# An unrolled recurrence whose expert matmuls are laid out by a planner at 2,048 columns a slot

### Which function is being tuned?

```python
def cell(h, x):                       # 256 sequential steps
    gi = x @ W_ih + b_ih
    gh = h @ W_hh + b_hh
    r = sigmoid(i_r + h_r); z = sigmoid(i_z + h_z)
    n = tanh(i_n + r * h_n)
    return (1 - z) * n + z * h
gate, up = split(bitlinear(hs, w_gate, norm_gate))   # 704 wide each
x = x + bitlinear(gate * sigmoid(gate) * up, w_down, norm_down)
xc = causal_conv_4(x, cond)
scores = softmax(xc @ gate_w.T)
combine = top6(scores), normalized
out = sum_e combine[:, e] * (silu(xc @ g_e.T) * (xc @ u_e.T)) @ w2_e.T   # 16 experts, 176 wide
out = out + the same form with the shared weights, 352 wide
x = x + out
```

### What does the change do?

All slots are written out; there is no loop. A planner (`expert_plan`) hands each slot 2,048 columns less those of the attention layer, filled with pieces of three matmuls of 256 columns (`gu`), two of 256 (`o`) or two of 256 (`c`), the output side three chunks behind. A block opens 8 slots earlier (slot 88, 152, 216, 280). `xc`, `xc_hi` and `xc_lo` have two buffers, so that a block may open while the one before still runs. Odd tiles run the attention layer over fewer slots (`CLOSE`). The result is added into `x1` in place; the copies `x1b` and `yt` are gone. The matmuls of `WARM` and `FIRST_WARM` are gone; 11 and 6 of 512 columns stand before the recurrence, and 14 of 512 in slot 87. The recurrent weights and the biases are loaded through ScalarE's queue, and the vector work of the start is reordered.

```diff
+Tile = namedtuple("Tile", "ht stat amax mag q qt unit sg gt v sq mx k2 mag2 q2 q2t down x1t conv halo")
+CLOSE = Tile(0, 0, 1, 3, 4, 5, (6, 8, 10), 0, 0, 1, 1, 2, 12, 14, 15, 16, 17, 18, (19, 20, 21, 22), 23)
+WIDE = Tile(1, 2, 3, 5, 6, 7, (8, 11, 14), 1, 1, 2, 3, 4, 18, 21, 22, 23, 24, 25, (26, 27, 28, 29), 30)
+TILE_AT = [CLOSE if n % 2 else WIDE for n in range(TILES)]
...
-M_OUT = ((7, 8, 8), (6, 6, 7), (6, 7, 8), (7, 8, 9))
-WARM = {0: 3, 1: 4, 58: 4, 59: 4, 60: 3, 61: 5, 62: 5, 63: 5}
-FIRST_WARM = {29: 6, 30: 12, 31: 12}
-M_RESULT, M_KEEP = 6, 7
...
-def start(j):
-    return 2 + (9 * j) // 4
-def at_slot(q, after, B, lo=0):
-    slot = [start(j) + (after if isinstance(after, int) else after[j % 4]) for j in range(NF)]
-    last = [(j, B - 1) for j in range(lo, NF) if slot[j] == q + 2 * STEPS and not (isinstance(B, int) and B == 0)]
-    return last + [(j, B) for j in range(lo, NF) if slot[j] == q and not (isinstance(B, int) and B >= BLOCKS)]
...
+BLOCK_AT = [STEPS * (2 * B + 2) + 24 for B in range(BLOCKS)]
+NR = NF - NSH
+CHUNKS = BLOCKS * NF
+PACE, BURST, FILL = 2048, 14, 512
+WARM, READY = 11, 6
...
+def attn_columns(t):
+    cols = 0
+    for n in range(TILES):
+        w, s = TILE_AT[n], t - STEPS * (n + 1)
+        cols += 512 * ((s == w.ht) + (s == w.x1t)) + 256 * (s == w.qt) + 768 * (s == w.q2t) + FC * D * (s == w.down)
+        cols += sum(4 * size for u, (_, size) in enumerate(UNITS) if s == w.unit[u])
+    return cols
...
+def expert_plan():
+    pe, at = {}, {name: {} for name in ("sig", "t", "t2", "a", "split", "result")}
+    gu = [Piece("gu", c, part) for c in range(CHUNKS) for part in range(4)]
+    outs = [Piece("o", c, part) for c in range(CHUNKS) for part in range(3)]
+    pairs = [NF * B + NSH + 2 * p for B in range(BLOCKS) for p in range(NR // 2)]
+    load, u_at = {}, {}
+    def vector(name, c, first):
+        t = max([first, *at[name].values()])
+        while load.get(t, 0) > 1 or load.get(t, 0) + attn_vector(t) > 2:
+            t += 1
+        load[t] = load.get(t, 0) + 1
+        at[name][c] = t
+        return t
+    t, credit = BLOCK_AT[0], 0
+    while outs:
+        credit += PACE - attn_columns(t)
+        todo = pe.setdefault(t, [])
+        if pairs and pairs[0] + 1 in u_at and t >= u_at[pairs[0]] + 2 and t >= BLOCK_AT[pairs[0] // NF] + R_CT + 1:
+            c = pairs[0]
+            if c % NF == NSH or at["a"].get(c - 1, t) < t:
+                pairs.pop(0)
+                todo.append(Piece("c", c, 0))
+                credit -= 512
+                for d in range(2):
+                    at["split"][c + d] = vector("a", c + d, max(t, at["t2"][c + d])) + 1
+        while True:
+            o, g = outs[0] if outs else None, gu[0] if gu else None
+            if o and not t >= at["split"].get(o.chunk, t) + (2 if o.part == 2 else 1):
+                o = None
+            if o and o.chunk % NF == 0 and o.part == 0 and o.chunk and not t > at["result"][o.chunk // NF - 1]:
+                o = None
+            if g and not (t >= BLOCK_AT[g.chunk // NF] and (g.chunk < 2 or t > at["t2"].get(g.chunk - 2, t))):
+                g = None
+            pick = o if o and (not g or 4 * (3 * o.chunk + o.part) < 3 * (4 * (g.chunk - LAG) + g.part)) else g or o
+            if not pick or credit < (256 if pick.kind == "o" else 384):
+                break
+            credit -= 512 if pick.kind == "o" else 768
+            (outs if pick.kind == "o" else gu).pop(0)
+            todo.append(pick)
+            c = pick.chunk
+            if pick.kind == "gu" and pick.part == 3:
+                u_at[c], at["sig"][c] = t, t + 1
+                vector("t2", c, vector("t", c, t + 1))
+                if c % NF < NSH:
+                    at["split"][c] = at["t2"][c] + 1
+            if pick.kind == "o" and pick.part == 2 and c % NF == NF - 1:
+                at["result"][c // NF] = t
+        credit = min(credit, 512)
+        t += 1
+    return pe, {name: {t: [c for c in slots if slots[c] == t] for t in set(slots.values())} for name, slots in at.items()}
+LAG = 3
+PE_AT, CHUNKS_AT = expert_plan()
+SLOTS = max(CHUNKS_AT["result"]) + 1
...
-        x1, x1b, yt = sb("x1", [P, 2, D], F32), sb("x1b", [P, 2, D], F32), sb("yt", [P, 2, D], F32)
+        x1 = sb("x1", [P, 4, D], F32)
         x1T = sb("x1T", [P, NC, HALO + 2 * P], F32)
-        xc = sb("xc", [P, NC, BLOCK], F32)
         tap = sb("tap", [P, NC, P], F32)
-        xc_hi, xc_lo = sb("xc_hi", [P, NC, BLOCK], F32R), sb("xc_lo", [P, NC, BLOCK], F32R)
+        xc_hi = sb("xc_hi", [P, 2, NC, BLOCK], F32R)
...
-        def program(e, gru, rest):
-            def half(i, par, prep=None, with_gru=True, attn=True, moe=True):
-                m = 2 * i + par
-                for s in range(STEPS):
-                    if with_gru:
-                        gru(m, par, s)
-                    B, q = (i - 1, s) if par else (i - 2, STEPS + s)
-                    rest(s, prep, m - 1 if attn else None, 1 - par, B if moe else None, q)
-            half(0, 0, prep=0, attn=False, moe=False)
-            half(0, 1, prep=1, moe=False)
-            half(1, 0, prep=2, moe=False)
-            half(1, 1)
-            with e.Fori(2, TILES // 2) as i:
-                half(i, 0)
-                half(i, 1)
-            half(TILES // 2, 0, with_gru=False)
-            half(TILES // 2, 1, with_gru=False, attn=False)
-            half(TILES // 2 + 1, 0, with_gru=False, attn=False)
-            for q in range(M_RESULT + 1):
-                rest(q, None, None, 0, BLOCKS, q)
-        def prep_piece(prep, s):
-            return PREP_AT.index(STEPS * prep + s) if prep is not None and STEPS * prep + s in PREP_AT else None
-        def gi_piece(prep, s):
-            k = -1 if prep is None else STEPS * prep + s - GI_AT
+        def program(gru, rest):
+            for t in range(SLOTS):
+                if t < T:
+                    gru(t)
+                rest(t)
...
-            e.dma_start(whf[:, :, :], w_hh).then_inc(S["ld_whh"], 16)
-            e.dma_start(cond[:, :, :], condT).then_inc(S["ld_whh"], 16)
-            e.dma_start(bias[:, 0, :], b_ih).then_inc(S["ld_whh"], 16)
-            e.dma_start(bias[:, 1, :], b_hh).then_inc(S["ld_whh"], 16)
+            e.dma_start(cond[:, :, :], condT).then_inc(S["ld_bias"], 16)
...
+            for _ in range(WARM):
+                e.matmul(bA[:, :], zer[:, 0:P], zer[:, :], start=True, stop=True)
...
+            def burst():
+                e.wait_ge(S["gi_ev"], 6 * GROUPS)
+                for _ in range(BURST):
+                    e.matmul(bO[:, 0:FILL], whh_hi[:, 0, 0:P], whh_hi[:, 0, 0:FILL], start=True, stop=True)
...
-            def keep_warm(count):
-                for _ in range(count):
-                    e.matmul(bM[1][:, 0:256], identb[:, :], tg[:, 0, 0:256], start=True, stop=True)
...
+            def experts(piece):
+                kind, c, part = piece
+                B, j, f = c // NF, c % NF, ORDER[c % NF]
+                if kind == "gu":
+                    g, xb = part // 2, B % 2
+                    if j == 0 and part == 0:
+                        e.wait_ge(S["xhi_act"], B + 1)
+                        if B == 0:
                             e.wait_ge(S["prep_lo"], PREP)
+                    if j == 0 and part == 1:
+                        e.wait_ge(S["xlo_pool"], B + 1)
+                    if part == 0 and c >= 2:
+                        e.wait_ge(S["m_t2"], c - 1)
+                    terms = [(wt, xp, k) for wt, xp in ((w13_hi, xc_hi), (w13_lo, xc_hi), (w13_hi, xc_lo)) for k in range(NC)]
+                    for i in range(3 * (part % 2), 3 * (part % 2) + 3):
+                        wt, xp, k = terms[i]
+                        mm = e.matmul(bM[c % 2][:, 256 * g:256 * g + 256], wt[:, f, g, k, :], xp[:, xb, k, :],
+                                      start=(i == 0), stop=(i == 5))
+                    if part % 2:
+                        mm.then_inc(S["m_u" if g else "m_g"], 1)
+                if kind == "c":
+                    if j == NSH:
+                        e.wait_ge(S["r_cT_act"], B + 1)
+                    if routed(c) > 0:
+                        e.wait_ge(S["m_a"], routed(c))
+                    for d in range(2):
+                        mm = e.matmul(bC[:, 256 * d:256 * d + 256], selb[:, (j + d - NSH) * P:(j + d - NSH + 1) * P], cT[:, :],
+                                      start=True, stop=True)
+                    mm.then_inc(S["m_c"], 1)
+                if kind == "o":
+                    if part == 0:
+                        if j == 0 and B > 0:
+                            e.wait_ge(S["y_done"], B)
+                        e.wait_ge(S["m_hi"], c + 1)
+                    if part == 2:
+                        e.wait_ge(S["m_lo"], c + 1)
+                    for t in range(2):
+                        mm = e.matmul(bO[:, t * D:(t + 1) * D], (act_hi, act_hi, act_lo)[part][:, c % 2, t * P:(t + 1) * P],
```

(198 more changed lines are left out.)

490 lines of the change are left out of this document (177 added, 313 removed).

### Where does the old version spend its time?

One profiled execution on the slowest core, in us unless ns is written; L12 is line 12 of the kernel. 1 busy time (PEld: TensorE's weight loads), 2 busy tenths in 40 slices (PEclk: granted clock), 3 DMA queues, 4 the chain that ended last, 5 costly groups with the idle time before them and its releaser, 6 DMA issues.

```text
span 672.9 us, 26607 instructions
## 1 busy us (share of the span) xinstructions
PE 616.6 (92%) x10638; PEld 556.5 (83%) x10638; DVE 397.0 (59%) x1707; ACT 260.5 (39%) x1177; POOL 261.9 (39%) x464
## 2 busy tenths in 40 slices
PE   5899976776799999999999998999999999999997
PEld 4788965565689988999889987899889888988996
DVE  4777566556547644567646665556556677665443
ACT  3455454355324422344423433234323433433332
POOL 1243255757433415224342335214242336543332
PEclk9555555555579755699966999589675999999999
DMA  8223252314100100001000010001000000000000
GB/s 314 77 96 109 84 163 69 96 50 119 33 3 4 34 2 2 3 2 35 3 3 19 3 34 7 2 2 35 2 3 26 2 3 2 2 1 17 1 1 17
DMA packets 12656, 24.93 MB, mean 37 GB/s; under 512 B 1984, under 2 KB 5184, under 8 KB 12400
## 3 DMA queue, kind: packets, MB, share of 16 engines
q1 hardware_dynamic: 12528, 23.17, 10.9%
HBM read 19.37 MB, written 3.80 MB: 34 GB/s over the span
## 4 chain that ended last, share of the span: by engine, by line
PE 83%; DVE 8%; ACT 4%; issue 3%; POOL 1%; DMA 1%; SPq 1%; POOLq 0%; DVEq 0%; ACTq 0%
PE bM L536 24%; PE bR L419 13%; PE bO L561 12%; PE bZ L419 12%; PE bN L435 4%; PE bN L419 4%; DVE h L808 3%; PE bM L493 2%; PE bC L547 2%; PE bM L405 2%; DVE h L811 2%; PE bA L467 2%; ACT h_mul L621 2%; ACT steps L624 1%; PE bA L480 1%
## 5 line engine op out<-in xcount | busy, mean ns | idle before, releaser
L419 PE MATMUL bR<-h,whh_hi 128*128 128x4 f16 x2048 | 151.0, 169 | 43.4 <-DVE h L808 30.9
L419 PEld LDWEIGHTS bR<-h,whh_hi 128*128 128x128 f16 x2048 | 114.4, 102 | 70.4 <-DVE h L808 44.7
L619 ACT ACTIVATE n_mul<-bR 128x8 f32<-128x8 f32 x256 | 46.3, 181 | 258.1 <-PE bR L419 257.1
L1144 POOL TENSOR_TENSOR act_lo<-act,act_hi 128x256 fp32r<-128x256 f32 x100 | 73.8, 738 | 155.9 <-ACT act_hi L687 155.9
L788 DVE TENSOR_TENSOR_SCAN n_sum<-n_mul,bN 128x24 f32<-128x24 f32 x256 | 51.7, 202 | 135.6 <-ACT n_mul L619 133.9
L419 PE MATMUL bZ<-h,whh_hi 128*128 128x4 f16 x2048 | 116.1, 165 | 0.0
L536 PE MATMUL bM<-xc_hi,w_hi 128*128 128x256 f32 x400 | 103.0, 342 | 0.4 <-DVE act L979 0.2
L419 PEld LDWEIGHTS bZ<-h,whh_hi 128*128 128x128 f16 x2048 | 99.5, 100 | 0.0
L808 DVE TENSOR_TENSOR_SCAN h<-h_mul,steps 128x24 f16<-128x24 f32 x256 | 62.0, 242 | 59.2 <-ACT steps L624 58.6
L536 PE MATMUL bM<-xc_hi,w_lo 128*128 128x256 f32 x400 | 88.0, 305 | 0.0
L536 PE MATMUL bM<-xc_lo,w_hi 128*128 128x256 f32 x400 | 87.4, 303 | 0.0
(11 more groups left out here) (197 smaller groups left out, 1273.5 us busy)
## 6 DMA issues: line engine op xcount, KB each, us to landing
stage<-in_w SPq DMA_DIRECT2D x37, 256.0 KB, 2.8
gi_scratch<-gis SPq DMA_DIRECT2D x7, 384.0 KB, 3.8
gi<-gi_scratch SPq DMA_DIRECT2D x7, 384.0 KB, 3.1
wgf<-in_wgT SPq DMA_DIRECT2D x1, 1408.0 KB, 8.7
xt<-in_xtok SPq DMA_DIRECT2D x8, 128.0 KB, 2.9
out<-yt SPq DMA_DIRECT2D x8, 128.0 KB, 1.7
wf<-in_w_ih SPq DMA_DIRECT2D x2, 384.0 KB, 4.5
whf<-in_w_hh SPq DMA_DIRECT2D x1, 768.0 KB, 5.5
```

The source lines that it names most:

```text
L419: mm = e.matmul(out_of(c), wt[:, k, g * D + c * P:g * D + (c + 1) * P], h16[:, part, 12 * k + 2:12 * k + 12:3], start=False, stop=False, s ...
L619: e.activation(n_mul[:, :, 2], flat(R[:, slot, :, :]), ACT.Sigmoid, scale=1 / WS).then_inc(S["r_done"], 1)
L1144: e.tensor_tensor(act_lo[:, j % 2, :], act[:, j % 3, :], act_hi[:, j % 2, :].bitcast(F32), ALU.subtract).then_inc(S["m_lo"], 1)
```

### How fast was the old version?

| | |
|---|---|
| median of 3 runs | 690.11 us (673.53 to 693.29) |
| span of the profiled execution | 672.9 us |
| PE busy | 616.6 us (92%) |
| DVE, POOL, ACT busy | 397.0, 261.9, 260.5 us |
| granted TensorE clock, mean | 0.769 |
| chain that ended last | PE 83%, DVE 8%, ACT 4%, issue 3% |

### What was predicted before the run?

TensorE was taken to set the time where the change acts, its speed depending on the granted clock. 174 us up to slot 88, 353 beside the recurrence and 91 behind it sum to 618 us, range 592 to 662.

### Did it help?

New time over old: 1.146, so slower.

The changed kernel took 774.72 us (median of 4 executions, 769.90 to 778.95), the kernel before 691.70 us beside it. The ratio is 1.146, with a 95% interval from 1.131 to 1.161: slower by 15%. The profiled execution has a span of 777.1 us, against 672.9 before, so 104.2 us are to be found. Executions of one kernel differ by the clock that each was granted, so further on the times of all executions of a run are given.

What follows compares the result with a forecast made beforehand.

Steps and rivals of the forecast that it cites:

- the second term: 168 slots from slot 88, beside the recurrence, at 2.1 us each, mostly at full clock: 353 us.
- The failing step: Beside the recurrence, an even load with no loop turn should hold the raised clock more often: 2.1 us a slot.
- The burst: Matmuls in slot 87 raise the clock there, as the dummies of slots 93 to 95 did before.
- The loop and the dummies: Beside the recurrence: no loop turn helps hold the clock; without dummies nothing raises it again, the risk in the 738 us case.
- The rival named: 2,048 columns a slot too thin to hold the clock, 120 of 168 slots at 3.1 us: 738 us; slower given 0.05.
- The smaller terms: Up to slot 88: 174 us, with 3 us saved by reordered loads; after the recurrence: 91 us for 103 before.
- the work behind slot 256: Experts start 8 slots sooner, so fewer slots follow the recurrence: end near slot 343, against about 359 before.

Runs made afterwards that it cites:

- the even filling: Changed kernel with the first matmul of each gate and up half done twice more during the recurrence, 1,024 more columns a chunk; 734.08 and 790.72 us.

### Why was the prediction wrong?

**The forecast was 618 us (592 to 662) and faster; measured were 774.72 us.** It was a sum of three terms: 174 us up to slot 88, 353 us for the 168 slots beside the recurrence, 91 us behind it. Measured in the profiled execution: 187.8, 479 (to 667 us) and 110 us. 126 us of the miss lie in the second term.

**The failing step: that an even load would hold the clock more often.** The prediction took 2.1 us a slot, "mostly at full clock". The changed kernel ran 164 slots at a granted clock of 0.50 (1.2 GHz) in 470 us, 2.87 us each; the kernel before averaged 2.35 us at 0.82. This lost clock is the main cause of the slower time. What lost it are two things that the change did together. It evened out TensorE's load between two steps of the recurrence: in the kernel before, attention's matmuls came on top of the experts' (a slot of the down projection adds 6 x 256 = 1,536 columns to 2,048 or more); the planner takes them off, and no slot of its plan has more than 2,560. And it put attention's matmuls behind the experts' in a slot, where they stood ahead (in the diff, `attn` now follows `experts`). With both put back, 2,048 columns a slot for the experts with attention on top and ahead of them, and all else of the change left in, the kernel took 674.7 and 691.7 us, and the clock was 0.77 from 190 to 580 us, where the changed kernel has 0.50; with a burst four matmuls longer it took 712.1 and 713.6 us at 0.68, and the changed kernel with that burst 776.4 and 778.4 us at 0.50. One of the two alone gave little: the even plan with attention ahead took 751.4 and 758.9 us, attention on top but behind 768.6 and 769.3 us.

The shape counts at the same mean: with the same work given out as 3,584 columns in each fourth slot and 1,536 in the others, attention still behind, it took 731 us at 0.69. The mean alone did not bring the clock back: raised to 2,362 columns, that of the kernel before, but spread evenly, it gave 804 us at 0.50. But the amount is not without effect: with 2,560 columns a slot, laid out by the same planner with empty slots between the blocks, the kernel took 713.8 and 751.8 us, at 0.74.

**The burst did what it was said to, for some 7 us.** It raised the clock at about 186 us; at about 193 us it was 0.50 again. With a second burst of 28 matmuls in slot 94 the clock held until 219 us, then stayed at 0.50 to the end of the recurrence, and the time was the same (772.8 and 777.8 us). The even load neither kept the clock nor raised it again. The Trainium skill, in "TensorE: Matmul & The Clock Gate", section "HAM oscillation — how this bites in real kernels", puts such losses down to gaps in which TensorE is idle. This case's trace does not agree: from 190 to 660 us TensorE was busy for 467.5 of 470 us, with no wait longer than 0.84 us, at 0.50.

**The loop and the dummies were credited with too much.** The prediction counted on the missing loop turn and feared for the missing dummies. The kernel before without its dummies took 665.1 and 697.7 us, the same as with them (662.0 to 690.5); the clock rose by itself at about 214 us. And with the loop written out, but attention on top and ahead as before, the time of 674.7 and 691.7 us was near that of before (663.8 to 688.0). Neither was the cause.

**The rival named was the right one, for a part of its reason, and too small.** It said that 2,048 columns would be too thin to hold the clock, 738 us with 120 of 168 slots at half clock. Nearly all slots were at half clock. But thinness alone isn't it: the kernel before with a tenth of the experts' matmuls left out, about 2,134 columns in a filled slot, still ran at 1.00 from 270 to 320 us.

**The smaller terms.** Slot 88 began at 187.8 us, not 174: the burst takes 4.6 us, and the changed kernel had reached 83 steps by 175 us where the kernel before had 87. In the tail 110 us stood for 91: TensorE waited 3.4, 2.7 and 2.5 us for the vector, POOL and scalar work of single chunks, and the clock was 0.50 until about 671 us. That the work behind slot 256 would shrink was right by count (the plan has 346 slots, where 343 were forecast), but not in time.

**What stays open.** Why the order in the slot counts: the trace doesn't show it, as the runs of matmuls between two steps hold the same columns. And how many us each part is worth, as the moment counts too. With attention on top, the kernel with it ahead took 674.7 and 691.7 us, with it behind 768.6 and 769.3; with a burst four matmuls longer, it was 712.1 and 713.6 against 744.1 and 755.3. From 300 to 580 us the clock was 0.70 and 0.63 with attention ahead, 0.52 and 0.53 behind. But the first two of these kernels are the same up to slot 96 on TensorE, and yet the clock outlived the same wait of 0.83 us there in one, and fell in the other, where the burst ended 0.55 us sooner.

### What carries over to other kernels?

Where TensorE's time is shared between a chain of tiny matmuls and a filler, look at the granted clock before evening out the filler: here a slot cost 2.04 us at 1.00 and about 3 us at 0.50, and lumps of work, with attention's matmuls ahead of the experts', got the high level back where an even flow of about the same mean didn't. A queue that is busy all the time says nothing about the level; the clock column of each stretch does. When a plan changes, compare the shape of the load and the order in it, and not just its sum.

### What was not expected of the hardware?

- TensorE can stay at 1.2 GHz for most of 470 us while it is busy for 467.5 of them; the same kernel then runs at 2.4 GHz a few us after the last step of the recurrence.
- Leaving out work need not save time: a tenth of the experts' matmuls less gave 680.1 and 694.3 us, against 670 to 684 for the whole.
- Adding work can save time: 768 columns a chunk (on average, in peaks) of matmuls whose result is overwritten took the changed kernel from 775 to 701 and 713 us.
- Executions of the same kernel can lie far apart by the clock alone: 734.1 us at 0.730 and 790.7 us at 0.639 with the even filling.
